# Split products for Q, V and K, an up projection in quadrants, no products that carry waits, and a new order of the rounds

**Profiler page.** How to read it: one execution, slowest core, us unless ns; L and a number is a source line. 1 busy time by engine, 2 the same in 40 slices (tenths; PEclk the granted TensorE clock), 3 DMA queues, 4 the chain that set the end, 5 groups by cost and what they waited for, 6 DMA issues and landing times.

```text
span 1253.7 us, 22098 instructions
## 1 busy us (share of the span) xinstructions
PE 1143.6 (91%) x7440; PEld 719.8 (57%) x7440; DVE 888.5 (71%) x1802; ACT 586.7 (47%) x1059; POOL 605.7 (48%) x595
## 2 busy tenths in 40 slices
PE   5899576799999999999999999999999999999985
PEld 2455444465666565656565656565656566665553
DVE  6765427495969696969696969696969687877543
ACT  3343042454545455545454545455454636364431
POOL 3213365546474646373737473737464655544110
PEclk9855577899999999999999999999999999999998
DMA  6323302001111212121202020212121212020000
GB/s 222 101 89 101 105 5 93 17 31 48 38 71 38 71 38 71 38 71 38 71 27 82 21 88 21 71 38 71 38 71 38 71 38 71 17 67 18 17 1 33
DMA packets 27607, 70.67 MB, mean 56 GB/s; under 512 B 4725, under 2 KB 11449, under 8 KB 27577
## 3 DMA queue, kind: packets, MB, share of 16 engines
q1 hardware_dynamic: 25528, 68.18, 15.9%
q0 software_dynamic: 2048, 2.10, 0.7%
HBM read 59.78 MB, written 10.49 MB: 56 GB/s over the span
## 4 chain that ended last, share of the span: by engine, by line
PE 61%; DVE 9%; issue 9%; ACT 8%; POOL 1%; DVEq 0%; POOLq 0%; ACTq 0%
PE ps_l L910 10%; PE ps_l L926 9%; PE ps_l L864 7%; ACT kbd L1235 6%; PE ps_s L793 5%; PE ps_l L883 5%; PE ps_l L874 5%; PE ps_l L804 4%; PE ps_o L816 3%; PE ps_l L847 2%; PE ps_l L939 2%; DVE fs L1019 2%; PE ps_l L900 2%; DVE xin L1157 2%; PE ps_s L788 2%
## 5 line engine op out<-in xcount | busy, mean ns | idle before, releaser
L926 PE MATMUL ps_l<-big,w 128*128 128x512 f32 x512 | 231.8, 596 | 0.0
L1360 POOL TENSOR_TENSOR fs<-fs,mx 128x1024 f32<-128x1024 f32 x64 | 127.3, 1989 | 169.2 <-DVE mx L1021 169.2
L1262 ACT ACTIVATE tz<-ps_l,tanh_b 128x512 f32<-128x512 f32 x128 | 88.1, 688 | 161.8 <-DVE big L1109 127.3
L926 PEld LDWEIGHTS ps_l<-big,w 128*128 128x128 f32 x512 | 94.7, 190 | 102.4 <-issue 98.9
L1109 DVE SCALAR_TENSOR_TENSOR big<-tz 128x512 f32<-128x512 f32 x128 | 120.4, 965 | 32.1 <-ACT tz L1263 31.6
L1355 POOL TENSOR_TENSOR fs<-fs,maskneg 128x1024 f32<-128x1024 f32 x64 | 134.0, 2118 | 0.0
L1019 DVE TENSOR_TENSOR fs<-ps_s,fs 128x1024 f32<-128x1024 f32 x64 | 77.8, 1216 | 63.1 <-PE ps_s L793 63.1
L1214 ACT ACTIVATE fs<-fs 128x1024 f32<-128x1024 f32 x64 | 67.7, 1058 | 116.2 <-POOL fs L1360 115.8
L1119 DVE SCALAR_TENSOR_TENSOR yt<-ps_l,cols,yt 128x512 f32<-128x512 f32 x32 | 24.0, 751 | 126.5 <-PE ps_l L926 126.5
L1219 ACT ACTIVATE ptr<-ps_l 128x512 f32<-128x512 f32 x128 | 69.6, 598 | 69.5 <-PE ps_l L804 69.5
L910 PE MATMUL ps_l<-hh,w1h 128*128 128x512 f32 x256 | 87.1, 421 | 3.0 <-DVE yt L1115 1.6
(11 more groups left out here) (223 smaller groups left out, 2336.8 us busy)
## 6 DMA issues: line engine op xcount, KB each, us to landing
fs<-in_fside SPq DMA_DIRECT2D x64, 512.0 KB, 4.2
xin<-in_x SPq DMA_DIRECT2D x32, 512.0 KB, 3.6
out<-xin SPq DMA_DIRECT2D x16, 512.0 KB, 2.6
w<-in_w SPq DMA_DIRECT2D x2, 1024.0 KB, 7.4
gel<-gout SPq DMA_DIRECT2D x16, 128.0 KB, 1.7
gcur<-gel SPq DMA_DIRECT2D x16, 128.0 KB, 2.0
wsel<-in_expert_w,gnow POOLq DMA_INDIRECT x64, 3.0
mask<-in_mask SPq DMA_DIRECT2D x1, 512.0 KB
```

Of the source, the lines that this page charges most:

```text
L926: last = mm(ps[:], w2[:, f, m * P:(m + 1) * P], big[:, f, :], start=(f == first), stop=(f == end - 1))
L1262: fn(tz[:, f % 2, 0, :], rb(f"w1_{f}"), ACT.Tanh, bias=tanh_b1[:, f:f + 1], scale=0.851)
L1360: gp.tensor_tensor(fs[i][:], fs[i][:], mx[:, i, :].unsqueeze(2).to_broadcast([P, H, S]), ALU.subtract).then_inc(*by_pool[i].step(f"sub{i}"))
```

**Old kernel.**

| what | value |
|---|---|
| median of three runs | 1255.4 us (1255.24 to 1255.42) |
| profiled execution | 1255.49 us, span 1253.7 us |
| busy, PE / DVE / ACT / POOL | 1143.6 / 888.5 / 586.7 / 605.7 us |
| stretch 742 to 804 us: PE / DVE / ACT / POOL busy | 60.46 / 50.13 / 30.72 / 33.24 of 62 us |
| granted TensorE clock in that stretch | 1.00 of 2.4 GHz |
| one round, start to start of the second tile's exponential | 697.77 to 762.43, 64.7 us |
| up projection in one round (L847, 8 records) | 2.03 us |
| products that carry a wait (L788, 128 records / L835, 32 records) | 24.7 / 5.1 us in all, idle before them 14.2 / 1.8 us |
| shift of x on POOL (L1350), two halves | 725.90 us, for 2.50 us |

**Task.**

```
L0  hidden = gelu(x @ down_W.T + down_b)                     # 64 wide
    hidden = where(valid, hidden @ expert_W[idx].T + expert_b[idx], hidden) + domain_emb[idx]
    x = layernorm(hidden @ up_W.T + up_b + x) * ln_gamma + ln_beta
L1  scale, shift = split(silu(sin_emb(timestep)) @ W_ada + b_ada)
    x = ln(x) * (1 + scale) + shift
    q, k, v = x @ Wq + bq, x @ Wk + bk, x @ Wv + bv          # 16 heads of 16
    ctx = softmax(mask(q @ k.T / 4 + attention_bias)) @ v
    x = x + ctx @ Wo + bo
    h = ln(x) * g2 + beta2
    x = x + gelu2(h @ W1 + b1) @ W2 + b2                     # 1024 wide
L2  rotate pairs of features by theta and phi of the sample
L3  basis = gram_schmidt(U) @ gram_schmidt(V).T
    strength = sigmoid(gate(mean of x)) * sigmoid(safety_score)
    x = x + strength * ((x @ basis) @ basis.T[:, :32] @ resp_w.T + resp_b + safety_bias)
```

**Modification.** The weights of Q, V and K are split once, during the first stage, into a rounded part and its remainder, by ScalarE and VectorE. In each round x is split in the same way (`x_high` on ScalarE, `x_low` on VectorE), and each projection is the sum of three F32R products. The expert outputs are arranged as two token halves by two row halves, so that `eh` has no zeros and the up projection runs as eight 64-row products in four quadrants of the array. The products that carried waits are gone; the wait stands before the last product of the preceding batch. Orders of the pieces on TensorE, VectorE and ScalarE and the banks are changed.

```diff
-        wq, wk, wv = (sb(n, [P, KC, D]) for n in ("wq", "wk", "wv"))
+        wqh, wkh, wvh = (sb(n, [P, KC, D], F32R) for n in ("wqh", "wkh", "wvh"))
+        wql, wkl, wvl = (sb(n, [P, KC, D], F32R) for n in ("wql", "wkl", "wvl"))
...
+            wq, wk, wv = (tmp(n, [P, KC, D]) for n in ("wq", "wk", "wv"))
...
+                    elif i == 19:
+                        fn(wqh[:], wq[:], ACT.Copy).then_inc(qkv_high, 1)
+                    elif i == 21:
+                        fn(wkh[:], wk[:], ACT.Copy).then_inc(qkv_high, 1)
+                    elif i == 23:
+                        fn(wvh[:], wv[:], ACT.Copy).then_inc(qkv_high, 1)
...
+                    elif i in (24, 26, 28):
+                        low, raw, high = ((wql, wq, wqh), (wkl, wk, wkh), (wvl, wv, wvh))[(i - 24) // 2]
+                        dve.wait_ge(qkv_high, (i - 22) // 2)
+                        link(v.tensor_tensor(low[:], raw[:], high[:].bitcast(F32), ALU.subtract))
...
-        front_act = Done(sem("front_act"), ["q0", "q1", "v0", "v1", "k0", "k1"])
+        front_act = Done(sem("front_act"), ["xh0", "xh1", "q0", "q1", "v0", "v1", "k0", "k1"])
...
         bank_of = dict(
-            y2r0=0, y2r1=2, wo0=1, wo1=0, ex=2, yr0=1, yr1=2, x2r0=3, x2r1=2, ta0=3, tb0=0, up0=1, up1=0, proj=2,
-            ta1=3, tb1=0, hr0=1, hr1=3, g1=0, g2=1, w1_0=3, w1_1=1, w1_2=0, w1_3=1, ta2=3, tb2=2, w1_4=0, w1_5=3,
-            w2a_0=2, w2a_1=0, xr0=3, xr1=2, w1_6=0, w1_7=1, ta3=2, tb3=3, q0=0, q1=1, v0=2, v1=0, k0=3, k1=1,
-            w2b_0=2, resp0=1, resp1=3, w2b_1=0, ct0=3, ct1=1)
+            y2r0=0, y2r1=3, ex=2, wo0=1, wo1=0, yr0=2, yr1=0, x2r0=1, x2r1=0, ta0=0, tb0=3, up0=2, up1=1,
+            ta1=3, tb1=1, proj=0, g1=2, hr0=1, hr1=3, g2=2, w1_0=1, w1_1=3, w1_2=2, w1_3=1, ta2=3, tb2=2, w1_4=0, w1_5=3,
+            w2a_0=0, w2a_1=1, xr0=3, xr1=2, ta3=1, tb3=0, w1_6=3, w1_7=2, q0=0, q1=1, v0=2, v1=0, k0=3, k1=1,
+            w2b_0=2, resp0=0, resp1=3, w2b_1=0, ct0=3, ct1=1)
...
-            def scores(i, s, j):
...
+            def scores_ready(i, s):
...
                     pe.wait_ge(prev[0].sem, prev[0].at(*prev[1:]))
-                mm(ps_s[:, 0, 0:ST], ident[:], eps[:], start=True, stop=True)
+            def scores(i, s):
                 for c in range(KC):
                     for h, s2 in ((0, 0), (1, 1), (1, 0), (0, 1)):
...
-            def probs_t(i, s, j):
+            def probs_t(i, s, j, ready=lambda: None):
                 pe.wait_ge(by_act[i].sem, by_act[i].at(f"exp{i}", s))
                 p2 = fs[i][:].rearrange("p (m t) k -> p m (t k)", t=2)
                 for b, n in ((0, "ta"), (1, "tb")):
                     ps = bank(f"{n}{i}", att_act, f"{n}{i}", s, j)
                     for m in range(4):
+                        if (b, m) == (1, 3):
+                            ready()
                         last = tr(ps[:, m * P:(m + 1) * P], p2[:, b * 4 + m, :], ident[:])
                     last.then_inc(*att_pe.step(f"{n}{i}"))
...
                         last = tr(ps[:, i * P:(i + 1) * P], rcx[:, i, c * P:(c + 1) * P], ident[:])
                     last.then_inc(*att_pe.step(f"ct{c}"))
...
-            def expert(s, j):
-                ps = bank("ex", front_dve, "ex", s, j)
+            def expert_ready(s, j):
+                bank("ex", front_dve, "ex", s, j)
                 pe.wait_ge(g_in, (s + 1) * (16 * ST))
                 pe.wait_ge(gel_in, (s + 1) * 16)
-                mm(ps[:, ST * S:ST * S + ST], ident[:], eps[:], start=True, stop=True)
+            def expert(s):
+                ps = rb("ex")
                 for i in T:
                     for h in range(TILE_B):
                         r = slice(h * A, (h + 1) * A)
                         last = mm(ps[r, i * S:(i + 1) * S], wsel[r, i, :], gcur[r, i * S:(i + 1) * S], start=True, stop=True)
                 last.then_inc(*front_pe.step("ex"))
-            def up(s, j):
+            def up_ready(s, j):
                 pe.wait_ge(front_dve.sem, front_dve.at("ex", s))
                 for b in range(2):
-                    ps = bank(f"up{b}", front_dve, f"up{b}", s, j)
-                    for i in range(2):
-                        last = mm(ps[:, i * D:(i + 1) * D], eh[:, 2 * b + i, :], wup[:], start=True, stop=True)
-                    last.then_inc(*front_pe.step(f"up{b}"))
+                    bank(f"up{b}", front_dve, f"up{b}", s, j)
+            def up(s):
+                for c in range(2):
+                    for h, r in ((0, 0), (1, 1), (1, 0), (0, 1)):
+                        rows_r = slice(r * A, (r + 1) * A)
+                        last = mm(rb(f"up{r}")[h * S:(h + 1) * S, c * D:(c + 1) * D], eh[rows_r, c * TILE_B + h, :], wup[rows_r, :],
+                                  start=True, stop=True)
+                last.then_inc(front_pe.sem, 2)
+                front_pe.next += 2
...
-            def project_f(name, w, done, s, j):
-                pe.wait_ge(front_pool.sem, front_pool.at("sh1", s))
+            def project_f(name, wh, wl, done, s, j):
                 for m in range(KC):
                     ps = bank(f"{name}{m}", done, f"{name}{m}", s, j)
-                    for k in range(KC):
-                        last = mm(ps[:], w[:, k, m * P:(m + 1) * P], xt[:, k, :], start=(k == 0), stop=(k == KC - 1))
+                    pe.wait_ge(front_act.sem, front_act.at("xh1", s))
+                    for p, (w, x) in enumerate(((wh, xh), (wl, xh), (wh, xl))):
+                        if p == 2:
+                            pe.wait_ge(front_dve.sem, front_dve.at("xl1", s))
+                        for k in range(KC):
+                            last = mm(ps[:], w[:, k, m * P:(m + 1) * P], x[:, k, :], start=(p == 0 and k == 0),
+                                      stop=(p == 2 and k == KC - 1))
                     last.then_inc(*front_pe.step(f"{name}{m}"))
-            def project(name, w, done, s, j):
-                pe.wait_ge(front_pool.sem, front_pool.at("sh1", s))
+            def project(name, wh, wl, done, s, j):
                 for b in range(2):
                     ps = bank(f"{name}{b}", done, f"{name}{b}", s, j)
                     for i in range(2):
-                        for k in range(KC):
-                            last = mm(ps[:, i * D:(i + 1) * D], xt[:, k, (2 * b + i) * P:(2 * b + i + 1) * P], w[:, k, :],
-                                      start=(k == 0), stop=(k == KC - 1))
+                        t = slice((2 * b + i) * P, (2 * b + i + 1) * P)
+                        for p, (w, x) in enumerate(((wh, xh), (wl, xh), (wh, xl))):
+                            for k in range(KC):
+                                last = mm(ps[:, i * D:(i + 1) * D], x[:, k, t], w[:, k, :], start=(p == 0 and k == 0),
+                                          stop=(p == 2 and k == KC - 1))
                     last.then_inc(*front_pe.step(f"{name}{b}"))
...
                 f, p, r = j + 1, j - 1, j - 2
                 for b, (done, step, back) in user.items():
                     user[b] = done, step, back - 1
-                if rear: to_tokens("y2r", rear_pe, rear_dve, "rot", "w2b_1", r, j)
-                if post: out_proj(p, j)
-                if front: expert(f, j)
-                if att: scores(1, j, j)
+                def for_expert():
+                    if front: expert_ready(f, j)
+                def for_second():
+                    if att: scores_ready(1, j)
+                def for_third():
+                    if att: scores_ready(2, j)
+                    if front: up_ready(f, j)
+                def for_fourth():
+                    if att: scores_ready(3, j)
+                if rear: to_tokens("y2r", rear_pe, rear_dve, "rot", "w2b_1", r, j, for_expert)
+                else: for_expert()
+                if front: expert(f)
+                if post: out_proj(p, j, for_second)
+                else: for_second()
+                if att: scores(1, j)
                 if post: to_tokens("yr", post_pe, post_act, "y", "wo1", p, j)
                 if rear:
                     pe.wait_ge(rear_pool.sem, rear_pool.at("x2", r))
                     to_features("x2r", x2, rear_pe, rear_act, "x2t", r, j)
-                if att: probs_t(0, j, j)
-                if front: up(f, j)
-                if att: context(0, j, j); scores(2, j, j)
+                if att: probs_t(0, j, j, for_third); scores(2, j)
+                else: for_third()
+                if front: up(f)
+                if att: probs_t(1, j, j)
                 if rear:
                     pe.wait_ge(rear_act.sem, rear_act.at("x2t1", r))
                     basis_proj(r, j)
-                if att: probs_t(1, j, j)
+                    gate1(r, j)
                 if post:
                     pe.wait_ge(post_dve.sem, post_dve.at("norm", p))
-                    to_features("hr", ptok, post_pe, post_dve, "hl", p, j)
-                if rear: gate1(r, j)
-                if att: context(1, j, j); scores(3, j, j)
```

(132 more changed lines are left out.)

**After the run.** The edit saved 2.2% of the run time.

| kernel | median, us | range, us | ratio to before, 95% interval |
|---|---|---|---|
| before | 1255.41 | 1255.24 to 1256.06 | 1 |
| changed | 1228.16 | 1227.01 to 1229.23 | 0.9782 [0.9765, 0.9799] |

The change takes 27.25 us off. The profiled execution of the changed kernel took 1227.66 us with a span of 1225.8 us. The page after has these busy times (each with its share of the span and the instructions).

A forecast was written before the change was run, and what follows sets the result against it. It took TensorE to bound the steady rounds: savings of 5.1 us a round, less waits that take some back, leave 2.1 us, 34 us over 16 rounds, so 1221 us, range 1198 to 1240.

The forecast's parts named there:

- TensorE bounds the round, so its work counts: Steady rounds: TensorE is busy 60.46 of 62 us, so what its order loses shows unless waits refill it.
- Q and K save 0.7 us each, V 0.5: Projections on TensorE: Q from 3.5 to about 2.8 us, K saving as much, V from 3.56 to 3.05.
- The fear that 256-column products would wait for their weights: Strongest way to the other side: 0.19 us each, V 4.5 us; with doubled bank waits about 1279 us.
- The rounding of x: Each round: adds about 1.4 us to ScalarE and VectorE each, behind other TensorE work.
- The quadrant up projection: Up projection on TensorE: should cost 1.0 us like the equally shaped scores, not 1.95, saving 0.9.
- The carriers save 1.4 us: Wait-carrying products on TensorE: 0.31 us each for four scores and 0.2 for the expert, saving 1.4 a round.
- The wait for the keys about 0.9 us: Before the first scores: TensorE waits for ScalarE's evictions, 0.47 us before and about 0.9 after.
- Waits of 0.8 us for the bank of x2 and 1.0 for the bank that VectorE empties after the up projection: First tile's transposed probabilities wait 0.8 us for ScalarE's x2 copy; second tile's transposes 1.0 for VectorE's two additions.
- Sum 2.1 us a round, 1221 us: Whole kernel: savings of 5.1 us a round less new waits leave 2.1, 34 us over 16 rounds.
- 0.7 for waits that go: TensorE's waits for context and keys, 0.7 us a round, counted among the savings.
- the 0.3 us of smaller bank waits: Smaller bank waits each round, counted as giving 0.3 us.

**Why the prediction was right, and which terms were mis-sized.**

The main cause: TensorE bounds the steady rounds. The change takes 3.9 us of work a round off it (63.25 to 59.38 us), and new and longer waits give 2.1 back (its idle time goes from 1.4 to 3.5 us). The round went from 64.66 to 62.90 us and the kernel from 1255.41 to 1228.16 us. Carriers are the tiny products of `ident` and `eps` whose only use was to carry a wait.

- **TensorE bounds the round, so its work counts.** Right. Issuing the up projection twice, 0.87 us more a round, cost 14.0 us; putting only Q, V and K back to float32 cost 18.8; putting only the carriers back cost 11.0. Moving half of the keys' eviction to idle VectorE time took 24.3 us off, so no other engine held the rounds at their length.
- **Q and K save 0.7 us each, V 0.5, as products of rounded parts.** Near: 0.63, 0.63 and 0.72 by start to start. The fear that 256-column products would wait for their weights at 0.19 us each did not come true. They start 0.118 us apart (24 records in 2.84 us), half of the 512-column ones' 0.233, although a weight load spans 188 to 190 ns in the profile; loads overlap the products. The Trainium skill, page "TensorE: Matmul & The Clock Gate", section "LDWEIGHTS (loading the stationary operand)", gives a load in ns as the column count over 1.2, an estimated 107 ns for 128 columns. The load records here are longer, 188 to 190 ns, but the products start only 118 ns apart; whether the loads set that spacing no run here shows. The rounding of x took 1.26 us on ScalarE and 1.28 on VectorE, near the 1.4 that was expected, and TensorE did not wait for it.
- **The quadrant up projection costs what the equally shaped scores do, saving 0.9.** Right: 0.97 us against 1.96. The Trainium skill, page "TensorE: Matmul & The Clock Gate", section "Packing small matmuls — row/col tiling", says that products in different tiles of the array run at once. The trace agrees: sixteen quadrant records of 256 columns in 0.97 us are 0.061 us each, a quarter of the 0.245 of a full-array record of the same width and type (eight in 1.96 us before), as four quadrants at once would give.
- **The carriers save 1.4 us.** This is the saving that was mis-sized: I priced each carrier at its own start-to-start time, 0.31 us. Put back in the changed kernel they cost 0.12 us each net, and the round grew by 0.5. Of the 0.31 us, 0.10 is paid only behind narrow products or behind a wait that really holds TensorE: behind full-array products a carrier took 0.21, with its met wait or without. Another 0.10 is paid at the change from full-array to quadrant products whether a carrier stands there or not (transposes that took 0.93 us took 1.02 with the scores right behind them). Removing the carriers with the new order around them brought about 1.0 us a round by the traces: five carriers of 1.5 us in all, less 0.5 by which the five batches ahead grew.
- **The wait for the keys about 0.9 us.** Right in mechanism and too small, the term that missed by most: 1.44 us. ScalarE evicts the end of Q, the context, V and K without idle time and is done 10.3 us after TensorE ended Q; TensorE's own work there (V, K and one batch of feed-forward products) shrank to 9.2 us, and its next product starts 0.3 us after ScalarE's end. With half of the keys' eviction on VectorE the wait vanished, and the round fell by those 1.44 us. With all of it on ScalarE and float32 products for Q, V and K the wait was 0.68 us. So 1.9 us a round of saved products bring only 1.1 to 1.2 while ScalarE holds all keys, and 1.9 once it does not (33.8 us between two kernels that both share the keys' eviction and differ only in the split products and their rounding).
- **Waits of 0.8 us for the bank of x2 and 1.0 for the bank that VectorE empties after the up projection.** Near: 0.69 and 0.82. Swapping two banks so that the first transposes need not wait for x2 took that wait to 0.25 and the kernel to 1223.4 us.
- **Sum 2.1 us a round, 1221 us.** Measured 1.76 by the round and 1.70 by the whole time. Part of the difference is in the adding: the savings as listed (0.7, 0.7, 0.5, 0.9, 1.4, and 0.7 for waits that go) make 4.9 us and not 5.1, which would have given 1.9 us a round and 1225 us. The rest is errors that nearly cancel. Too much was expected of the carriers (0.4) and of Q and K (0.1), and too little wait for the keys (0.5). On the other side the waits for x2 and behind the up projection were 0.3 smaller, V and the up projection 0.3 cheaper, and the 0.3 us of smaller bank waits did not show. That leaves less than 0.1 us. So the nearness of the sum owes something to luck.

**What to carry to other kernels.**

When the bounding engine's work is cut in a stretch, add up the neighbour engine's evictions over the same stretch first: the cut is worth only what lies above that sum, and moving one eviction to an idle engine can be worth as much as the whole change (24.3 us against 27.3). Every bank or buffer assignment decides which eviction a product waits for, and such a wait can be read off before the run, from the eviction's end in the trace of before against the start of the next user. Price a small product by the difference with and without it, at the place where it stands, and not by its own start-to-start time: here 0.12 us against 0.31.

**What the runs showed of the hardware.**

A tiny full-array product took 0.21 us from start to start behind other full-array products, whether it carried a semaphore wait that was already met or none. It took 0.31 behind products on 64 or 32 columns of the array, or after a wait that held TensorE. Going from full-array products straight to quadrant products costs about 0.1 us: a batch of transposes took 1.02 us instead of 0.93, the output projection 3.63 instead of 3.53, when no tiny product stood in between. The F32R products showed no loss at 256 columns against 512: 0.118 and 0.233 us apart, at full clock. Four quadrants' float32 records started 0.061 us apart, against 0.245 for full-array ones.
